# A metaformer layer on one core: the gate's columns centred once, a negated maximum, and scatters in pairs

## The chip, the cores and the metric

The kernel runs on one core of a Trainium2 chip. The metric is the device time of one execution in microseconds (us). Before the change three runs took 4786.3, 4798.8 and 4800.9 us, median 4798.8. The core has TensorE (PE, matmuls and transposes; PEld is its loading of weights), VectorE (DVE), ScalarE (ACT) and GpSimd (POOL); SyncE (SP) issues most of the transfers. Each engine runs its own instruction list in order, and they wait for each other by semaphores.

## What is computed

One layer over 8 images of 64x64 tokens with 256 channels: a normalisation, an attention that goes first along the rows and then along the columns of each image, a depthwise convolution of the values (lepe), and a mixture of 8 experts, in which each token goes to the one that its gate prefers.

```python
h  = _ln_c(x)
x2 = x + (attention(h) + lepe) @ Wo.T + bo        # x2: tokens of the gate and the experts
t  = _ln_t(x2)                                    # (x2 - mean) / sqrt(var + 1e-5), over 256 channels
logits = t @ gate_w + gate_b
probs  = softmax(logits); idx = argmax(probs); prb = probs[idx]
pos    = (cumsum(one_hot(idx)) * one_hot(idx)).sum(-1) - 1     # place in the expert's queue, up to a capacity
out    = x2 + expert[idx](t) * prb                # tokens over the capacity get 0
```

The gate is a matrix of 256 x 8. Subtracting a token's mean and then multiplying by the gate is the same as multiplying the token by a gate whose every column has had its own mean over the 256 rows taken off; the division by the deviation can then follow the product.

## The kernel before

The program has four stages, one behind the other. **Rows** (`by_rows`, to about 1296 us): normalise, q, k and v by matmuls, attention along the rows. **Convolution** (to 1689 us). **Columns** (`by_columns`, to 2876 us): attention along the columns, output projection, x2, the gate, and beside it the routing of the image before. **Experts** (from 3011 us): chunks of 512 tokens through the two matrices of an expert, w1 and w2.

Rows and columns go in steps: 16 of 4 lines (256 tokens) to an image, 128 in all. A step s works on several tiles of different age at once: `s.plus(-3)` is the tile of three steps ago. In image 0 and in image 7 the steps are written out, between them a hardware loop runs one image per turn, with the 16 steps of an image unrolled in it. POOL and SP have all steps written out.

In a step s of the columns PE does the scores of tile s (L608), transposes the attention output o of s-3 (L717) and the normalised token tile hn of s-5 (L640), transposes the weights of s-1 (L620, behind `o_done`), multiplies y of s-3 (L733), the gate of s-5 (L746), the values of s-1 (L632). DVE divides the output of s-2 by its sums (`normalised`, L1018 and L1020, ends with `o_done`), adds the mask to the scores of s (L1006), takes their maximum (L1011), changes its sign (L1012, for the bias of ACT's exponentials, L831), writes hn of s-4 (`centred`, L1043: minus the mean, times `rstd`), adds x2 of s-3 (L1171, behind y), takes its statistics (L1035, L1038), and adds the gate's bias to the logits of s-5 (L1028). `soft`, with L1006 to L1012, is used by the rows stage too.

POOL turns variances into `rstd` (L1365, L1368), copies q and k of the next step (L1418), adds lepe to o (L1426) and scatters routing entries: an image has 4096 tokens, 32 to a partition, and one indirect transfer (L1374) writes the entries of 128 tokens (their number and probability) to their slots in a table in device memory. The routing of image i runs on DVE in steps 7 to 12 of image i+1, a part each (`SHIFT` to `SUMS`); its last part, `slots`, waits for `r_free`, which POOL gives when the 32 scatters of the image before have landed (`slots_written`). POOL then scatters from step 13 on, three transfers a step. What is left of image 6 behind the last step goes in one go, then the 32 of image 7. SP loads the next image's q and k (4 MB each) in step 3 of an image.

The lines of this section are those of the kernel before; with the change the same code stands some ten lines lower.

Of the kernel before, what the change touches and what calls it, by code (L numbers as in the profile page):

```python
# [15 lines left out]
P = 128  # L16
# [95 lines left out]
def metaformer_kernel(nc, x, mask_h, mask_w, wqT, bq, wkT, bk, wvT, bv, bands, blepe, woT, bo,  # L112
# [43 lines left out]
    with ExitStack() as ctx:  # L156
# [49 lines left out]
        with ExitStack() as attention:  # L206
# [57 lines left out]
            hn = sba("hn", [P, 2, TT, C])  # L264
# [66 lines left out]
        stat2, eps2, rstd2, hn_ready = sem("stat2"), sem("eps2"), sem("rstd2"), sem("hn_ready")  # L331
# [25 lines left out]
        SCATTER_FIRST, SCATTER_EACH = 13, 3  # L357
# [233 lines left out]
        def _(pe):  # L591
# [5 lines left out]

            def scores(turn, q, k):
# [109 lines left out]
            def by_columns(s):  # L708
# [10 lines left out]
                q = s.plus(-5)  # L719
                if q.valid:  # L720
                    need(pe, hn_ready, q.index + 1)
                    need(pe, hT_done, q.index)
                    four_transposes(ps_p[2], hn[:, q.par]).then_inc(hT_ready, 1)
# [12 lines left out]
                q = s.plus(-5)  # L736
# [82 lines left out]
        def _(act):  # L819
# [89 lines left out]
            def by_columns(s):  # L909
# [7 lines left out]
                q = s.plus(-5)  # L917
# [44 lines left out]
        def _(dve):  # L962
# [16 lines left out]

            dve.wait_ge(r_ready, 5)  # L980
# [21 lines left out]
            def soft(turn, m, sc, mx):  # L1002
# [8 lines left out]
                link(nc.vector.tensor_reduce(mx[:, :], sc[:, :, :], AX_X, ALU.max))  # L1011
                nc.vector.tensor_scalar(mx[:, :], mx[:, :], -1.0, None, ALU.mult).then_inc(mx_done, 1)  # L1012
# [12 lines left out]
            def logits(q):  # L1025
                need(dve, g_ready, q.index + 1)
                need(dve, lg_stored[q.par], 32 * q.turn)
                nc.vector.tensor_tensor(  # L1028
                    lg_st[:, q.par], ps_p[3][:, 0:TT * E].rearrange("p (t e) -> p t e", t=TT),
                    gb_sb[:, :].unsqueeze(1).broadcast_to([P, TT, E]), ALU.add).then_inc(lg_ready, 1)  # L1030
# [122 lines left out]
            def by_columns(s):  # L1153
# [7 lines left out]
                q = s.plus(-4)  # L1161
                if q.valid:
                    need(dve, rstd2, q.index + 1)
                    need(dve, hT_ready, q.index - 1)
                    centred(hn[:, q.par], x2_st[:, q.par], 1, TT, hn_ready)
                q = s.plus(-3)
                if q.valid:
                    need(dve, xr_load[q.par], 16 * (q.turn + 1))
                    need(dve, x2_stored[q.par], 32 * q.turn)
                    need(dve, y_ready, q.index + 1)  # L1170
# [4 lines left out]
                    stats(x2_st[:, q.par], 1, TT, stat2)  # L1175
                q = s.plus(-5)
                if q.valid:
                    logits(q)
                if s.follows:
# [9 lines left out]
                    if s.s == SUMS:  # L1189
                        slots(i)  # L1190
# [135 lines left out]
        def _(pool):  # L1326
# [80 lines left out]
            def by_columns(s):  # L1407
                q = s.plus(-4)
                if q.valid:
                    inverse_deviation(1, TT, stat2, q.index, 1e-5, eps2, rstd2)  # L1410
# [168 lines left out]
```

## Time and profile before

| | us |
|---|---|
| three runs | 4786.3, 4798.8, 4800.9 (median 4798.8) |
| the profiled execution, whole | 4784.6 |
| its span, first to last instruction | 4782.9 |
| rows stage, 128 steps | 30 to 1296 |
| convolution | 1296 to 1689 |
| columns stage, 128 steps | 1689 to 2876 |
| end of the routing, start of the experts | 2876 to 3011 |
| experts | 3011 to 4783 |

A profile comes from one execution. The span lies 1.7 us under that execution's own time, and that execution lies 14.2 us under the median of the three runs. Busy time of an engine is an average over a stretch; what a step waits for is read from the timeline of the step. Start and length are us from the span's start; "mean ns" and min/median/max are durations of one instruction. "Idle before" is the time for which the engine stood still ahead of an instruction, with what released it; "issue" there means that nothing in the profile explains it.

### The profile page before, as it was taken

Reading aid. Unit: us, or ns where it says so; the run is one execution under the profiler, and the core shown is the slowest. Engines: PE = TensorE matmul, PEld = TensorE weight load, DVE = VectorE, ACT = ScalarE, POOL = GpSimd, SP = SyncE. Lnnn points to the kernel's source line nnn. Section 1 sums busy time; section 2 is a strip of 40 time slices with the busy share of each in tenths; the row PEclk is TensorE's granted clock in tenths of the full one; section 3 lists DMA queues with packets and bytes.
Section 4 is the critical chain, followed back from the end, with each engine's and each line's share of the span. In section 5 each row is a group of like instructions: output and inputs, shape, how many; then the busy total and the mean of one; then the engine's idle time right before and its main releaser. Section 6 shows DMA issues by size and latency. Waiting matters only on the chain.

```text
span 4782.9 us, 136864 instructions
## 1 busy us (share of the span) xinstructions
PE 4197.8 (88%) x53840; PEld 3759.2 (79%) x53840; DVE 3331.5 (70%) x6277; ACT 2617.9 (55%) x6569; POOL 2172.8 (45%) x2266
## 2 busy tenths in 40 slices
PE   6999999999798858887888782899999999999996
PEld 5878778878687758777777772788888898988996
DVE  5677667767533347888878893677777777777776
ACT  4767667767633247665666661444444454444443
POOL 2222222222100035666767677455555565655665
PEclk9999999999899979888889896899999999999998
DMA  6777767777679986556665553132222313132000
GB/s 177 208 203 206 201 196 203 203 200 208 174 170 296 281 241 206 174 127 181 190 182 146 161 127 108 29 109 78 78 79 75 108 45 115 43 112 103 10 0 1
DMA packets 834038, 687.87 MB, mean 144 GB/s; under 512 B 385464, under 2 KB 790352, under 8 KB 825024
## 3 DMA queue, kind: packets, MB, share of 16 engines
q1 hardware_dynamic: 738656, 510.49, 37.8%
q0 software_dynamic: 60000, 127.81, 7.9%
q10 hardware_dynamic: 34816, 41.95, 3.7%
q8 instruction: 365, 5.98, 0.6%
q14 instruction: 201, 1.65, 0.1%
HBM read 637.40 MB, written 292.67 MB: 194 GB/s over the span
## 4 chain that ended last, share of the span: by engine, by line
PE 59%; DVE 10%; issue 9%; DMA 8%; POOL 6%; ACT 4%; SPq 2%; DVEq 0%; ACTq 0%; POOLq 0%
PE ps_t L808 12%; PE ps_s L791 11%; PE ps_p L668 9%; PE ps_s L608 4%; PE ps_p L675 4%; PE ps_t L620 4%; DMA tok_g<-slot_table,slots_of 3%; PE ps_p L701 3%; PE ps_p L733 3%; PE ps_p L640 2%; ACT r_q L862 2%; POOL slot_table L1374 2%; PE ps_s L701 2%; PE ps_t L701 1%; PE ps_t L632 1%
## 5 line engine op out<-in xcount | busy, mean ns | idle before, releaser
L808 PE MATMUL ps_t<-w2x,h_high 128*128 128x256 f32 x4544 | 848.4, 288 | 29.6 <-DVE h_low L1272 29.6
L808 PEld LDWEIGHTS ps_t<-w2x,h_high 128*128 128x128 f32 x4544 | 720.6, 194 | 42.5 <-DVE h_low L1272 36.2
L808 PE MATMUL ps_t<-w2x,h_low 128*128 128x256 f32 x2272 | 648.0, 285 | 0.0
L950 ACT ACTIVATE h_raw<-ps_s,w1x 128x512 f32<-128x512 f32 x568 | 392.0, 690 | 451.6 <-PE ps_s L791 435.3
L791 PE MATMUL ps_s<-fT_high,w1x 128*128 128x512 f32 x2272 | 619.5, 394 | 7.1 <-DMA w1x<-w_halves,weights_of 3.9
L1272 DVE TENSOR_TENSOR h_low<-h_raw,h_high 128x512 fp32r<-128x512 f32 x568 | 383.1, 687 | 338.5 <-ACT h_high L953 338.5
L831 ACT ACTIVATE c_ex<-c_sc,c_max 128x64 f32<-128x64 f32 x2048 | 502.7, 335 | 74.3 <-DVE c_max L1012 73.8
L831 ACT ACTIVATE r_ex<-r_sc,r_max 128x64 f32<-128x64 f32 x2048 | 502.9, 334 | 43.3 <-DVE r_max L1012 40.6
L791 PEld LDWEIGHTS ps_s<-fT_high,w1x 128*128 128x128 f32 x2272 | 423.2, 189 | 101.6 <-issue 8.4
L1464 POOL DMA_INDIRECT xg<-out,tok_g x300 | 316.6, 1055 | 406.3 <-DVE yo L1260 218.8
L1389 POOL TENSOR_TENSOR xb_st<-x_in,bo_sb 128x512 f32<-128x512 f32 x128 | 164.2, 1283 | 637.9 <-DMA x_in<-in_x 637.9
L808 PEld LDWEIGHTS ps_t<-w2x,h_low 128*128 128x128 f32 x2272 | 440.3, 194 | 0.0
L1006 DVE TENSOR_TENSOR r_sc<-ps_s,masks 128x1024 f32<-128x1024 f32 x128 | 156.7, 1225 | 336.9 <-PE ps_s L608 336.9
L953 ACT ACTIVATE h_high<-h_raw 128x512 fp32r<-128x512 f32 x568 | 359.0, 632 | 18.0
L939 ACT ACTIVATE fT_high<-ps_p 128x512 fp32r<-128x512 f32 x144 | 78.4, 596 | 528.6 <-PE ps_p L773 528.6
L791 PE MATMUL ps_s<-fT_low,w1x 128*128 128x512 f32 x1136 | 356.2, 395 | 0.0
L1511 POOL DMA_INDIRECT out<-yo,tok_s x284 | 289.1, 1018 | 86.6 <-issue 86.6
L1418 POOL COPY c_q<-big 128x512 f32<-128x512 f32 x128 | 139.7, 1091 | 371.8 <-issue 370.2
L668 PE MATMUL ps_p<-xnT,wq_sb 128*128 128x256 f32 x1024 | 255.3, 393 | 49.2 <-ACT r_q L862 46.7
L1365 POOL TENSOR_SCALAR veps<-mv 128x2 f32<-128x2 f32 x256 | 62.3, 243 | 514.8 <-DVE mv L1038 501.9
L1374 POOL DMA_INDIRECT slot_table<-r_pair,r_slot_i x256 | 258.0, 1008 | 78.9 <-issue 75.2
L733 PE MATMUL ps_p<-wo_sb,oT_sb 128*128 128x256 f32 x1024 | 271.0, 413 | 0.6 <-ACT oT_sb L914 0.6
(169 smaller groups left out, 9464.6 us busy)
## 6 DMA issues: line engine op xcount, KB each, us to landing
band<-in_bands ACTq DMA_DIRECT2D x128, 320.0 KB, 5.5
v_rows<-v_st SPq DMA_DIRECT2D x256, 132.0 KB, 2.9
v_in<-v_rows SPq DMA_DIRECT2D x128, 264.0 KB
x_in<-in_x SPq DMA_DIRECT2D x128, 256.0 KB, 4.1
xb_rows<-xb_st SPq DMA_DIRECT2D x256, 128.0 KB, 3.5
q_cols<-r_q SPq DMA_DIRECT2D x128, 256.0 KB, 3.0
k_cols<-r_k SPq DMA_DIRECT2D x128, 256.0 KB, 3.6
lepe_rows<-big SPq DMA_DIRECT2D x64, 512.0 KB, 9.4
```

The source lines that it names most:

```text
L668: last = nc.tensor.matmul(ps_p[bank][:, ST * m:ST * m + ST], wt[:, c, P * m:P * m + P], xnT[:, c, :], start=(c == 0), stop=(c == KC - 1))
L701: last = nc.tensor.matmul(bank[:, :, to], band[:, g % T_RING, ch % GROUP, P * (BLOCKS - 1 - blk):P * (BLOCKS - blk)], v_ch[:, :, of], star ...
L733: last = nc.tensor.matmul(ps_p[1][:, C * t:C * t + C], oT_sb[:, e, P * t:P * t + P], wo_sb[:, e, :], start=(e == 0), stop=(e == 1))
L791: last = nc.tensor.matmul(ps_s[:, f % 2, :], w1_hl[par][w_][:, c, P * f:P * f + P], x_[:, c, :], start=(k == 0), stop=(k == 3 * KC - 1))
L808: last = nc.tensor.matmul(ps_t[:, C * i:C * i + C], x_[:, f, rows], w2_hl[par][w_][:, f, :], start=(k == 0), stop=(k == 3 * FB - 1))
L831: last = nc.scalar.activation(ex[:, line, :], sc[:, line, :], ACT.Exp, bias=mx[:, line:line + 1])
L950: nc.scalar.activation(h_raw[:, f, :], ps_s[:, f % 2, :], ACT.Relu, bias=b1_sb[par][:, f:f + 1]).then_inc(relu_done, 1)
L953: nc.scalar.activation(h_high[:, f, :], h_raw[:, f, :], ACT.Copy).then_inc(h_high_done, 1)
L1272: nc.vector.tensor_tensor(h_low[:, f, :], h_raw[:, f, :], h_high[:, f, :].bitcast(F32), ALU.subtract).then_inc(h_low_done, 1)
L1374: nc.gpsimd.indirect_dma_start(out=slot_t, out_offset=bass.IndirectOffsetOnAxis(ap=r_slot_i[:, t:t + 1], axis=0), in_=r_pair[:, t, :], in_ ...
L1464: nc.gpsimd.indirect_dma_start(out=xg[n % RING][:, i, :], out_offset=None, in_=out_t, in_offset=bass.IndirectOffsetOnAxis(ap=tok_g[:, n % ...
L1511: nc.gpsimd.indirect_dma_start(out=out_t, out_offset=bass.IndirectOffsetOnAxis(ap=tok_s[:, par, i:i + 1], axis=0), in_=yo[par][:, i, :], i ...
```

## The change

Three edits, and what they entail:

- The gate works on x2. At the start PE multiplies a matrix of ones by the gate, which gives each column's sum in every partition, and DVE takes 1/256 of it off the gate. In a step PE transposes x2 itself, one step earlier (s-4) than it did hn, and the gate follows in that step. DVE multiplies the products by `rstd` and adds the bias, by one operation for each of the two halves of a tile, right behind `soft`; hn, its buffer and its semaphore go. `rstd` now has two buffers in the columns stage, by the parity of the step.
- `tensor_reduce` writes the maximum with its sign changed, so that L1012 goes, in both stages.
- `SCATTER_EACH` is 2 in place of 3: all 16 steps from step 13 on scatter. Of image 6, 16 transfers are left behind the last step where 8 were.

```diff
-        SCATTER_FIRST, SCATTER_EACH = 13, 3
+        SCATTER_FIRST, SCATTER_EACH = 13, 2
...
+            for c in range(KC):
+                last = nc.tensor.matmul(ps_p[0][:, 0:E], ones[:, :], gw_sb[:, c, :], start=(c == 0), stop=(c == KC - 1))
+            last.then_inc(gate_sums, 1)
+            pe.wait_ge(gate_centred, 1)
...
-                q = s.plus(-5)
-                if q.valid:
-                    need(pe, hn_ready, q.index + 1)
+                q = s.plus(-4)
+                if q.valid:
+                    need(pe, x2_ready, q.index + 1)
                     need(pe, hT_done, q.index)
-                    four_transposes(ps_p[2], hn[:, q.par]).then_inc(hT_ready, 1)
+                    four_transposes(ps_p[2], x2_st[:, q.par]).then_inc(hT_ready, 1)
...
-                q = s.plus(-5)
+                q = s.plus(-4)
                 if q.valid:
                     need(pe, hT_done, q.index + 1)
                     need(pe, lg_ready, q.index)
...
+            dve.wait_ge(gate_sums, 1)
+            nc.vector.scalar_tensor_tensor(gw_sb[:, :, :], ps_p[0][:, 0:E].unsqueeze(1).broadcast_to([P, KC, E]),
+                                           -1.0 / C, gw_sb[:, :, :], ALU.mult, ALU.add).then_inc(gate_centred, 1)
...
-                link(nc.vector.tensor_reduce(mx[:, :], sc[:, :, :], AX_X, ALU.max))
-                nc.vector.tensor_scalar(mx[:, :], mx[:, :], -1.0, None, ALU.mult).then_inc(mx_done, 1)
+                nc.vector.tensor_reduce(mx[:, :], sc[:, :, :], AX_X, ALU.max, negate=True).then_inc(mx_done, 1)
...
                 need(dve, g_ready, q.index + 1)
+                need(dve, rstd2, q.index + 1)
                 need(dve, lg_stored[q.par], 32 * q.turn)
-                nc.vector.tensor_tensor(
-                    lg_st[:, q.par], ps_p[3][:, 0:TT * E].rearrange("p (t e) -> p t e", t=TT),
-                    gb_sb[:, :].unsqueeze(1).broadcast_to([P, TT, E]), ALU.add).then_inc(lg_ready, 1)
+                settle(dve)
+                for t in range(TT):
+                    last = nc.vector.scalar_tensor_tensor(lg_st[:, q.par, t, :], ps_p[3][:, E * t:E * t + E],
+                                                          rstd[:, q.par, t:t + 1], gb_sb[:, :], ALU.mult, ALU.add)
+                last.then_inc(lg_ready, 1)
...
-                q = s.plus(-4)
-                if q.valid:
-                    need(dve, rstd2, q.index + 1)
-                    need(dve, hT_ready, q.index - 1)
-                    centred(hn[:, q.par], x2_st[:, q.par], 1, TT, hn_ready)
+                q = s.plus(-5)
+                if q.valid:
+                    logits(q)
                 q = s.plus(-3)
                 if q.valid:
+                    need(dve, hT_ready, q.index - 1)
...
-                q = s.plus(-5)
-                if q.valid:
-                    logits(q)
...
                     if s.s == SUMS:
+                        need(dve, g_ready, s.index - 3)
                         slots(i)
```

On DVE, the last step in the loop of the columns, from the maximum to the end of the step. The names are outputs, then inputs; c_max is the maximum, x_st is x2, lg_st the logits. Before:

```order
L1011 TENSOR_REDUCE c_max<-c_sc 128x16 [waits s_taken]
L1012 TENSOR_SCALAR c_max<-c_max 128x16 [waits vector_chain]
...
L81 ISA [waits rstd2]
L1043 TENSOR_SCALAR hn<-x_st,mv,rstd 128x256 [waits hT_ready]
L1043 TENSOR_SCALAR hn<-x_st,mv,rstd 128x256
...
L1171 TENSOR_TENSOR x_st<-ps_p,x_r 128x512 [waits y_ready]
...
L1035 BN_STATS stat<-x_st 128x6 [waits x2_ready]
L1035 BN_STATS stat<-x_st 128x6
...
L1028 TENSOR_TENSOR lg_st<-ps_p,gb_sb 128x16 [waits lg_stored0]
```

And now:

```order
L1021 TENSOR_REDUCE c_max<-c_sc 128x16 [waits s_taken]
...
L81 ISA [waits rstd2]
L1040 SCALAR_TENSOR_TENSOR lg_st<-ps_p,rstd,gb_sb 128x8 [waits lg_stored0]
L1040 SCALAR_TENSOR_TENSOR lg_st<-ps_p,rstd,gb_sb 128x8
...
L81 ISA [waits hT_ready]
L1182 TENSOR_TENSOR x_st<-ps_p,x_r 128x512 [waits y_ready]
...
L1047 BN_STATS stat<-x_st 128x6 [waits x2_ready]
L1047 BN_STATS stat<-x_st 128x6
```

The logits stand where the sign change and hn stood, and wait for rstd2 there; x2 of the step now also waits for the transposes (hT_ready), and the statistics end the step.

On PE, the same step, each group's first instruction with its waits (o is the attention output, c_ex the exponentials, hT_sb the transposed tile of the gate). Before:

```order
L608 MATMUL ps_s<-c_k,c_q 64x64 [waits s_taken]
...
L717 MATMUL ps_p<-ident,o 128x128 [waits oT_done,lepe_added]
...
L640 MATMUL ps_p<-ident,hn 128x128 [waits hT_done,hn_ready]
...
L620 MATMUL ps_t<-ident,c_ex 128x128 [waits o_done,e_ready]
...
L733 MATMUL ps_p<-wo_sb,oT_sb 128x256 [waits x2_ready,oT_done]
...
L746 MATMUL ps_p<-gw_sb,hT_sb 128x8 [waits lg_ready,hT_done]
...
L632 MATMUL ps_t<-v_in,c_exT 64x33 [waits v1_load0,eT_done]
```

And now:

```order
L614 MATMUL ps_s<-c_k,c_q 64x64 [waits s_taken]
...
L723 MATMUL ps_p<-ident,o 128x128 [waits oT_done,lepe_added]
...
L646 MATMUL ps_p<-ident,x_st 128x128 [waits hT_done,x2_ready]
...
L626 MATMUL ps_t<-ident,c_ex 128x128 [waits o_done,e_ready]
...
L739 MATMUL ps_p<-wo_sb,oT_sb 128x256 [waits x2_ready,oT_done]
...
L752 MATMUL ps_p<-gw_sb,hT_sb 128x8 [waits lg_ready,hT_done]
...
L638 MATMUL ps_t<-v_in,c_exT 64x33 [waits v1_load0,eT_done]
```

The order on PE stays; the second group of transposes waits for x2_ready in place of hn_ready, and the gate's wait for lg_ready, word for word the same, now asks for logits that DVE writes in the same step.

## Rows read from the trace of the kernel before

**Rows 1.** The head of the page.
```profile
span 4782.9 us, 136864 instructions
```

**Rows 2.** Stretches: length, PE, PEld, DVE, ACT, POOL busy (instructions), clock, DMA, GB/s.
```profile
1689.00:2876.00 1187.00, 950.54 (x20173) 873.87 (x20166) 951.86 (x1952) 761.00 (x2414) 747.15 (x823) 0.88 0.61 172
```

**Rows 3.** Stretches of the columns, L1012 alone: length, busy (its count), clock, DMA, GB/s.
```profile
1772.40:1813.80 41.40, 1.86 (x6) 1.00 0.61 156
1984.70:2008.10 23.40, 1.24 (x3) 1.00 0.51 120
2008.10:2042.70 34.60, 1.15 (x3) 0.75 0.94 333
2042.70:2069.80 27.10, 1.29 (x3) 0.94 0.51 125
2069.80:2111.60 41.80, 0.98 (x4) 0.86 0.47 123
...
2746.20:2820.00 73.80, 8.48 (x9) 0.98 0.54 133
```

**Rows 4.** Three of these stretches with all engines, columns as in rows 2.
```profile
1772.40:1813.80 41.40, 41.08 (x964) 38.41 (x964) 38.37 (x85) 36.37 (x115) 25.69 (x31) 1.00 0.61 156
...
2042.70:2069.80 27.10, 23.57 (x489) 21.20 (x487) 24.72 (x45) 19.28 (x59) 22.16 (x26) 0.94 0.51 125
...
2746.20:2820.00 73.80, 64.47 (x1443) 58.60 (x1442) 71.74 (x129) 54.29 (x173) 62.88 (x70) 0.98 0.54 133
```

**Rows 5.** Timeline of DVE: start, length, operation, [idle before it and releaser].
```profile
2037.01 0.69 DVE L1171 TENSOR_TENSOR x_st<-ps_p,x_r 128x512 f32<-128x512 f32 x1 [10.21 <-DMA x_r<-xb_rows]
```

**Rows 6.** Timeline of POOL, one round of a step with scatters.
```profile
2731.90 1.11 POOL L1374 DMA_INDIRECT slot_table<-r_pair,r_slot_i  x1 [0.18 <-issue]
...
2734.61 0.97 POOL L1374 DMA_INDIRECT slot_table<-r_pair,r_slot_i  x1 [0.30 <-issue]
2735.60 0.25 POOL L1365 TENSOR_SCALAR veps<-mv 128x2 f32<-128x2 f32 x1
...
2740.16 1.06 POOL L1374 DMA_INDIRECT slot_table<-r_pair,r_slot_i  x1 [0.17 <-issue]
```

**Rows 7.** Groups by line, columns stage: count | busy us, mean ns | idle before.
```profile
L1043 DVE TENSOR_SCALAR hn<-x_st,mv,rstd 128x256 f32<-128x256 f32 x246 | 138.6, 604 | 11.6 <-POOL rstd L1368 10.3
...
L1012 DVE TENSOR_SCALAR c_max<-c_max 128x16 f32<-128x16 f32 x128 | 51.6, 403 | 4.4
...
L1028 DVE TENSOR_TENSOR lg_st<-ps_p,gb_sb 128x16 f32<-128x16 f32 x122 | 20.5, 168 | 0.3 <-issue 0.2
```

**Rows 8.** L1012 in the rows stage (min/median/max ns), and that stage's chain.
```profile
L1012 DVE TENSOR_SCALAR r_max<-r_max x128: 174/174/1291, 49.6 to 1296.2; 128x16 f32<-128x16 f32 x128
...
by line: PE ps_p L668 34.0%; PE ps_p L675 16.0%; PE ps_s L608 11.4%; PE ps_t L620 9.5%; issue 7.5%; ACT r_q L862 7.1%; PE ps_p L640 5.6%; ACT r_ex L831 3.9%; DVE r_sc L1006 1.2%; DVE r_max L1011 1.2%; DVE r_max L1012 1.1%; PE ps_t L632 0.8%
```

**Rows 9.** Timelines of DVE and PE in step 10 of image 2.
```profile
2078.06 1.22 DVE L1011 TENSOR_REDUCE c_max<-c_sc 128x16 f32<-128x1024 f32 x1
...
2079.52 0.73 DVE L1043 TENSOR_SCALAR hn<-x_st,mv,rstd 128x256 f32<-128x256 f32 x2
2080.18 0.68 DVE L1171 TENSOR_TENSOR x_st<-ps_p,x_r 128x512 f32<-128x512 f32 x1
...
2079.75 0.95 PE L746 MATMUL ps_p<-gw_sb,hT_sb 128*128 128x8 f32 x8
```

**Rows 10.** The SCALAR_TENSOR_TENSOR of the routing (min/median/max ns).
```profile
L1072 DVE SCALAR_TENSOR_TENSOR r_oh<-r_cum,r_eq x8: 616/618/619, 1932.4 to 2913.2; 128x256 f32<-128x256 f32 x8
```

**Rows 11.** Timeline of POOL behind the last step.
```profile
2914.37 0.98 POOL L1374 DMA_INDIRECT slot_table<-r_pair,r_slot_i  x1 [0.30 <-issue]
2915.66 0.97 POOL L1374 DMA_INDIRECT slot_table<-r_pair,r_slot_i  x1 [0.30 <-issue]
2920.36 0.97 POOL L1374 DMA_INDIRECT slot_table<-r_pair,r_slot_i  x1 [3.72 <-DVE r_pair L1100]
...
2971.02 1.04 POOL L1454 DMA_INDIRECT tok_g<-slot_table,slots_of  x1 [2.11 <-DMA slot_table<-r_pair,r_slot_i]
```

More of the change, by code:

```diff
@@ L263, in metaformer_kernel @@
             x2_st = sba("x2_st", [P, 2, TT, C])
-            hn = sba("hn", [P, 2, TT, C])
             oT_sb = sba("oT_sb", [P, 2, ST])
@@ L330, in metaformer_kernel @@
         oT_ready, oT_done, y_ready, x2_ready = sem("oT_ready"), sem("oT_done"), sem("y_ready"), sem("x2_ready")
-        stat2, eps2, rstd2, hn_ready = sem("stat2"), sem("eps2"), sem("rstd2"), sem("hn_ready")
+        stat2, eps2, rstd2 = sem("stat2"), sem("eps2"), sem("rstd2")
+        gate_sums, gate_centred = sem("gate_sums"), sem("gate_centred")
         hT_ready, hT_done, g_ready, lg_ready = sem("hT_ready"), sem("hT_done"), sem("g_ready"), sem("lg_ready")
@@ L916, in by_columns @@
                                          ).then_inc(oT_done, 1)
-                q = s.plus(-5)
+                q = s.plus(-4)
                 if q.valid:
@@ L1174, in by_columns @@
                     dve.wait_ge(x2_ready, q.index + 1)
-                    stats(x2_st[:, q.par], 1, TT, stat2)
-                q = s.plus(-5)
-                if q.valid:
-                    logits(q)
+                    stats(x2_st[:, q.par], q.par, TT, stat2)
                 if s.follows:
@@ L1409, in by_columns @@
                 if q.valid:
-                    inverse_deviation(1, TT, stat2, q.index, 1e-5, eps2, rstd2)
+                    inverse_deviation(q.par, TT, stat2, q.index, 1e-5, eps2, rstd2)
                 q = s.plus(1)
```

## The prediction

> **What bounds the kernel now.** I read the page's head first: the span is 4782.9 us [rows 1], the time of the run that was profiled 4784.6. Then the stages: the columns stage takes 1187 us for 128 steps, and no engine fills it: PE is busy 951, DVE 952, POOL 747, at a granted clock of 0.88 [rows 2]. So it has to be cut by kind of step. Every step has one L1012, so its count behind a stretch is the number of steps in it [rows 3]; what the engines did in three of these stretches stands in [rows 4]:
>
> - Six plain steps of image 0, with no scatter anywhere: 41.4 us, 6.9 each. PE is busy 41.08 of them. PE is the floor of a step.
> - Steps 0 to 2 of image 2: 23.4 us, 7.8 each.
> - Steps 3 to 5 of image 2: 34.6 us, clock 0.75. SP loads the next image here, 8 MB, and L1171 then stands 10.21 us for x_r behind it [rows 5]. The transfer sets these steps.
> - Steps 6 to 8 of image 2: 27.1 us, 9.0 each; PE is busy 23.57.
> - Steps 9 to 12 (DVE routes the image before): 41.8 us, 10.5 each.
> - Steps 0 to 8 of image 7, which has no image to load: 73.8 us, 8.2 each; DVE is busy 71.74, PE 64.47.
>
> Why 8.2 where PE needs 6.9? POOL's round in such a step goes from the first scatter at 2731.90 to the next first one at 2740.16 [rows 6], 8.26 us with no wait for data; the three scatters take 3.70 of them. DVE looks full too, but two of its operations are stretched: hn (L1043) has a mean of 604 ns and the sign change (L1012) one of 403 [rows 7], where the usual L1012 of the rows stage takes 174 [rows 8]. Both read and write SBUF while POOL copies. So where it scatters POOL sets the pace, and part of DVE's busy time is waiting for it.
>
> **The change, part by part.**
>
> *Two scatters in place of three.* One scatter to the next is 1.29 us [rows 11], so POOL's round falls from 8.26 to 6.97, about PE's 6.9. I take 7.1 for a step in which both are near their limit. Image 7, steps 0 to 8: 73.8 - 9 x 7.1 = 9.9; PE's own 64.47 bounds it at 9.3, and I take **9.3**. Steps 6 to 8 of images 2 to 6: 27.1 against 21.3 at 7.1 each gives 5.8; but their clock is 0.94, and if PE keeps its 23.57 it is 3.5. I take 5.0, nearer the first, as PE's idle time here came from POOL: 5 x 5.0 = **25**. Steps 3 to 5: nothing, the transfer ends them whatever goes before. Steps 0 to 2: 0.2 an image, **1**; what PE lacks there isn't POOL's doing. Steps 13 to 15 hold the seam of the loop: nothing. Steps 8 to 12 now scatter too, 2.6 us of POOL each; the four from 9 on last 10.5, and POOL's round with two scatters is 7.0. POOL's wait for an image's last scatters moves from step 7 to step 12. Such a wait took 2.11 us at the end [rows 11]; behind it stands step 13 of POOL, and DVE's slots wait for its release; with 10.5 against 7.0 + 2.1 it is covered, and without that cover it costs 2 us in six images, 12.
>
> *hn and the sign change leave DVE.* That is 2 x 604 + 403 = 1.61 us a step, 206 us in all. Most of it was cover: DVE did it while PE went through the weights and y. In step 10 of image 2 PE goes on from y to the gate (L746) at 2079.75, hn runs from 2079.52 to 2080.25 and L1171 starts at 2080.18 [rows 9]. Without hn L1171 starts at most 0.4 sooner, since it needs y. The logits move into that hole and leave the tail of the step, 0.17 [rows 7]. I take 0.3 for a routing step, 1.2 an image, over seven images **8**. In plain steps PE is the floor: 0.
>
> *Logits.* Two SCALAR_TENSOR_TENSOR of 128x8 replace one addition of 128x16. The trace has none of this size. The nearest rows are the addition it replaces, 168 ns [rows 7], and the same operation on 128x256, 618 ns [rows 10]: the pair costs 0.17 (both together as one) to 1.24; I take 2 x 0.17 = 0.34, by the row that is nearest in size. It lies ahead of y, hidden. But it brings a wait: PE's gate now needs the logits of the tile before from DVE's same step, where it had a step of slack. In that step 10 the maximum ends at 2079.28, the logits would end at 2079.65, and PE's gate began at 2079.75 [rows 9]. Behind the gate PE queues the values and the next scores, for which DVE waits. I charge 0 and keep 0.1 a step, 13 us, for the range.
>
> *The transposes of x2 a step earlier.* As many operations as before; x2 is ready in DVE's step before, and PE has values, scores and four transposes to do ahead of them. DVE's new wait for them ahead of L1171 asks for a tile two steps old. SP's queue keeps its order, and the logits are stored where they were. 0.
>
> *The sign change in the rows stage.* soft() is shared. The chain there is PE's, with the 174 ns of L1012 covered mostly; but some L1012 last up to 1291, and 1.1% of the chain over 1190 us, 13 us, lies on it [rows 8]. Between 0 and 13; I take **6**, as part of what is saved becomes PE's next wait.
>
> *The end.* The scatters of image 6 start in step 125. Eight more of the 32 now fall behind the last step, 8 x 1.29 = 10.3 us of POOL. Their last one starts at 2915.66, and POOL's next work waits 3.72 us for DVE's r_pair, which waits for them [rows 11]: on the path. But POOL had hardly a gap in these steps before, and from step 125 on it has the same 32 to do; lost is only what it idles in shorter rounds. Between 0 and 10.3; I take **+2**. The two matmuls and the DVE operation at the start lie under the first load: 0.
>
> **Sum:** 9.3 + 25 + 1 + 8 + 6 - 2 = 47 us, from 4784.6 to 4737.6. The median of the runs shown, 4798.8, is 14.2 above the profiled run; the same gain on it gives **4751**, my forecast.
>
> **Rivals.**
>
> *A. Hidden anyway.* Steps 6 to 8 gain 3.5 x 5 = 17, image 7 gives 9, the routing and rows stages nothing, the end costs its full 10, the gate its 13: 17 + 9 - 10 - 13 = 3, 4796. For it: PE is within 15% of these steps, and PE's floor stays. Against: the rounds of POOL at 8.2 are real, and nothing else fills them.
>
> *B. Slower: the gate waits for the logits.* If each new operation costs the 0.62 of L1072, the pair takes 1.24 and PE stands 0.9 us in every step in which it starts level with DVE, some 100 of 128: 90 - 47 = 43 slower, 4842. It decides from 0.5 us a step on. For it: it is a row of this very operation. Against: that row has 32 times the elements.
>
> *C. Larger.* If POOL's round falls clear below PE's, steps 0 to 2 and 6 to 8 run at 6.9: 23.4 + 27.1 - 41.4 = 9.1 an image, 45; image 7 gives 73.8 - 62.1 = 11.7, the rows stage 13, routing 8: 78, or 4721. Beside it: the Trainium skill (SBUF — State Buffer, section "SBUF: two separate sides") says that a DVE operation that uses both ports keeps GpSimd from writing DMA descriptors, so that a short transfer lasts several times as long beside it; by that, scatters would themselves shorten once hn is gone. The trace doesn't agree: amid hn a scatter takes 0.97 to 1.11 [rows 6], and the last ones with no hn near take 0.97 [rows 11].
>
> That the change isn't what it says is excluded by the order of the instructions: no hn, no L1012, scatters in pairs.
>
> **Chances.** Forecast 0.63, A 0.18, B 0.09, C 0.10. A measurement of this kernel tells about 0.3%, 14 us, from no change. So faster 0.73 (forecast and C), within 0.18, slower 0.09. The range reaches over C's 4721, with some room for the spread of the runs before (14.6), and to A's 4796: 4713 to 4796.
>
> **What would show it.** Steps 0 to 8 of image 7 in 64 to 65 us, with POOL's round near 7; steps 6 to 8 in 21 to 23.5; steps 3 to 5 as they were; routing steps 0.3 shorter, with more of L1171's wait for y; a pair of logits near 0.34 us and no wait of PE for it above 0.1; the end about 2 us longer. It is wrong if PE's gate waits for the logits, if steps 9 to 12 grow because POOL scatters there now, or if DVE stands at r_free in step 12.

## The result and the profile after

The changed kernel takes 4776.1 us in the median of 20 runs (4767.7 to 4786.4), the kernel before 4790.9 beside it (20 runs, 4781.8 to 4803.0): a ratio of 0.997, interval 0.9961 to 0.9978. It is faster by some 15 us, a third of the 47 that I forecast. The profiled run took 4775.9 us, 8.7 under that of before.

The head of its page, against [rows 1]:
```profile
span 4774.2 us, 136617 instructions
```
Stretches of the changed kernel: length, PE, PEld, DVE, ACT, POOL busy (instructions), clock, DMA, GB/s. First the columns [rows 2], then steps 0 to 2, 3 to 5, 6 to 8 and 9 to 12 of image 2 and steps 0 to 8 of image 7 [rows 3, 4]:
```profile
1683.70:2863.10 1179.40, 954.60 (x20185) 880.63 (x20179) 794.73 (x1701) 757.03 (x2415) 740.57 (x821) 0.88 0.61 173
1985.00:2009.10 24.10, 22.84 (x485) 21.30 (x485) 17.08 (x38) 18.60 (x58) 16.27 (x19) 0.93 0.44 104
2009.10:2045.10 36.00, 25.51 (x474) 23.82 (x473) 17.19 (x38) 17.30 (x57) 17.27 (x21) 0.72 0.94 333
2045.10:2069.50 24.40, 22.30 (x490) 20.76 (x489) 17.73 (x39) 18.81 (x59) 21.65 (x25) 1.00 0.56 144
2069.50:2110.80 41.30, 30.92 (x642) 27.98 (x641) 33.84 (x76) 23.36 (x77) 26.29 (x29) 0.87 0.46 114
2743.20:2808.90 65.70, 63.02 (x1444) 58.34 (x1443) 51.36 (x112) 54.39 (x173) 56.82 (x63) 1.00 0.59 149
```
DVE lost 157 us of work in the columns, the stage lost 7.6. Image 7 is as forecast, 73.8 to 65.7. Steps 6 to 8 lost 2.7 where I had 5.0; steps 3 to 5, charged nothing, grew by 1.4.

The same for all images, in us, from one profile each; a step runs from the end of DVE's reduction to its maximum (L1011 before, L1021 after) to the end of the next step's. Kernels of the experiments stand beside it:

| kernel | rows stage | image 0 | images 1-6, steps 0-2 | 3-5 | 6-8 | 9-12 | 13-15 | image 7, 0-8 | 9 on |
|---|---|---|---|---|---|---|---|---|---|
| before | 1246.5 | 146.8 | 137.8 | 206.0 | 156.7 | 251.3 | 158.5 | 73.9 | 55.8 |
| after | 1240.9 | 149.6 | 142.0 | 217.9 | 143.1 | 243.9 | 162.9 | 65.7 | 54.2 |
| four buffers (e1) | 1238.8 | 150.0 | 136.7 | 208.0 | 143.0 | 242.3 | 163.4 | 66.8 | 52.0 |
| three scatters (e2) | 1239.1 | 149.4 | 141.0 | 214.2 | 143.8 | 253.1 | 166.7 | 71.6 | 56.7 |
| before, two scatters (e3) | 1249.8 | 147.6 | 133.3 | 209.2 | 148.4 | 251.1 | 156.0 | 64.0 | 54.1 |
| before, negated alone (e6) | 1242.0 | 150.6 | 138.0 | 205.3 | 154.1 | 250.1 | 163.0 | 71.0 | 54.4 |
| gate behind the values (e7) | 1239.7 | 153.7 | 144.1 | 217.0 | 150.0 | 246.8 | 161.7 | 70.7 | 53.7 |
| load in parts (e4) | 1239.1 | 145.2 | 138.3 | 136.6 | 150.7 | 252.2 | 166.3 | 65.2 | 54.3 |

From the last maximum to the experts' start it is 135.4 us before and 138.8 after. The convolution, on which no edit bears, varies over the profiles of this study from 386.9 to 396.5, so a difference under some 5 us in one cell tells little by itself. Four kernels were profiled twice (the changed one, e1, e2 and e10, again as r1 to r4): their cells differ by up to 4.0 us, in steps 9 to 12 by up to 6.7.

What is new stands in the waits of the columns (engine, tile, line <- what it waited for: us in total, times, longest):
```profile
DVE lg_st L1040 <- DMA gate_logits<-lg_st: 62.7, 6, 11.2
...
PE ps_s L614 <- issue: 54.1, 44, 4.3
PE ps_p L752 <- DVE lg_st L1040: 46.9, 6, 8.2
```
Six waits of DVE's logits for the store of earlier logits, one in step 5 of each of images 1 to 6, and six of PE's gate for those logits. This is step 5 of image 2: SP's queue, then DVE, then PE.
```profile
2010.01 0.60 SPq L512 DMA_DIRECT2D big<-q_cols  x1
2010.66 0.47 SPq L512 DMA_DIRECT2D big<-k_cols  x1
...
2013.05 1.25 SPq L573 DMA_DIRECT2D gate_logits<-lg_st  x2
```
```profile
2025.13 1.22 DVE L1021 TENSOR_REDUCE c_max<-c_sc 128x16 f32<-128x1024 f32 x1
2036.31 0.36 DVE L1040 SCALAR_TENSOR_TENSOR lg_st<-ps_p,rstd,gb_sb 128x8 f32<-128x8 f32 x2 [9.96 <-DMA gate_logits<-lg_st]
2037.84 0.69 DVE L1182 TENSOR_TENSOR x_st<-ps_p,x_r 128x512 f32<-128x512 f32 x1 [1.17 <-DMA x_r<-xb_rows]
...
2040.60 0.26 DVE L1027 RECIPROCAL c_rec<-ps_t 128x16 f32<-128x16 f32 x1 [1.00 <-PE ps_t L638]
```
```profile
2036.82 1.85 PE L752 MATMUL ps_p<-gw_sb,hT_sb 128*128 128x8 f32 x8 [7.29 <-DVE lg_st L1040]
2038.60 1.94 PE L638 MATMUL ps_t<-v_in,c_exT 64*64 64x33 f32 x64
2040.46 1.77 PE L614 MATMUL ps_s<-c_k,c_q 32*64 32x64 f32 x56
```
The logits' store, 8 KB, is issued 2.4 us behind the 8 MB load of the next image, on the same queue, and DVE's wait for it ends 23 us later. Before, the logits stood behind L1171, whose wait for x_r [rows 5] was already over by then, and the gate asked for the logits of a step earlier. Now both stand in the wait, and the gate comes behind it, ahead of the values and the next scores. In the kernel before, PE did the gate within the wait and started the values as soon as they were there:
```profile
2029.25 0.95 PE L746 MATMUL ps_p<-gw_sb,hT_sb 128*128 128x8 f32 x8
2036.13 1.93 PE L632 MATMUL ps_t<-v_in,c_exT 64*64 64x33 f32 x64 [5.93 <-DMA v_in<-v_rows]
```
Behind the wait the gate is also twice as long, 1.85 us for 0.95: the granted clock is 0.50 there, after some 7 us in which PE stood, where it was 1.00 at 2029.25 in the kernel before.

### The profile page after: what moved, and what is told of

It reads as the page before. It is cut to its first block, busy times and chain, and to the rows that moved or that the text cites. A ratio compares the mean times of both kernels' runs of the same rounds, so it can differ in the third digit from the quotient of the medians.

```text
span 4774.2 us, 136617 instructions
## 1 busy us (share of the span) xinstructions
PE 4194.1 (88%) x53844; PEld 3767.3 (79%) x53844; DVE 3123.4 (65%) x5894; ACT 2610.1 (55%) x6569; POOL 2166.5 (45%) x2266
## 4 chain that ended last, share of the span: by engine, by line
PE 67%; DMA 8%; issue 8%; DVE 6%; POOL 4%; ACT 3%; SPq 2%; ACTq 0%; POOLq 0%; DVEq 0%
PE ps_t L814 12%; PE ps_s L797 11%; PE ps_p L674 10%; PE ps_s L614 5%; PE ps_t L626 5%; PE ps_p L681 5%; PE ps_p L739 4%; DMA tok_g<-slot_table,slots_of 3%; PE ps_p L707 3%; PE ps_p L646 2%; DMA gate_logits<-lg_st 2%; PE ps_t L638 2%; ACT r_q L868 2%; PE ps_s L707 2%; PE ps_t L707 2%
## 5 line engine op out<-in xcount | busy, mean ns | idle before, releaser
L1016 DVE TENSOR_TENSOR r_sc<-ps_s,masks 128x1024 f32<-128x1024 f32 x128 | 156.7, 1225 | 391.1 <-PE ps_s L614 391.1
L844 ACT ACTIVATE r_exT<-ps_t 128x1024 f32<-128x1024 f32 x128 | 131.1, 1024 | 267.5 <-PE ps_t L626 267.5
```

## The experiments

**Four buffers for the logits (e1).**
```diff
-lg_st = sba("lg_st", [P, 2, TT, E])
+lg_st = sba("lg_st", [P, 4, TT, E])
...
-need(dve, lg_stored[q.par], 32 * q.turn)
+need(dve, lg_stored[q.s % 4], 32 * (q.b * (STEPS // 4) + q.s // 4))
```


> The changed kernel with the logits' tile lg_st four deep instead of two, so that a tile's logits no longer need the store of the tile two before. Theory (the store queued behind the image's 8 MB holds up DVE's logits, then PE's gate, then the values behind it): the six waits of the logits in step 5, 62.7 us in sum, vanish, PE's gate starts without the 46.9 us of waits for the logits, and steps 3 to 5 of images 1 to 6 go back from 217.9 to about 206 us. The profiled time falls by about 12 us, from 4776 to 4764, ratio to the kernel before 0.9945. Rival (the transfer alone sets these steps, and the wait for the store only stands where the wait for x_r stood): steps 3 to 5 stay within 3 us of 217.9 in sum, the time stays at 4776, ratio 0.997.

4756.3 us, ratio 0.993 (0.9917 to 0.9943): 20 us under the changed kernel where 12 were expected. The waits are gone, and in step 5 of image 2 the gate is done ahead of the values, inside the wait for the transfer:
```profile
2028.18 0.95 PE L752 MATMUL ps_p<-gw_sb,hT_sb 128*128 128x8 f32 x8
2036.79 1.93 PE L638 MATMUL ps_t<-v_in,c_exT 64*64 64x33 f32 x64 [7.66 <-DMA v_in<-v_rows]
2038.65 1.98 PE L614 MATMUL ps_s<-c_k,c_q 32*64 32x64 f32 x64
```
Over six images, counted from the issue of the load, the values start 26.8 us behind it before, 28.6 after, 26.9 here; the maximum of step 6 is ready at 33.5, 35.1 and 33.6. So the transfer still ends the wait at the same point, and what stands behind it on PE grew by 1.6 us, about the gate. Steps 3 to 5 take 208.0 in place of 217.9.

**The parts by themselves (e2, e3, e6).** The first edit in the changed kernel is e2, its reverse in the kernel before e3, the second in the kernel before e6.
```diff
-SCATTER_FIRST, SCATTER_EACH = 13, 2
+SCATTER_FIRST, SCATTER_EACH = 13, 3
```
```diff
-link(nc.vector.tensor_reduce(mx[:, :], sc[:, :, :], AX_X, ALU.max))
-nc.vector.tensor_scalar(mx[:, :], mx[:, :], -1.0, None, ALU.mult).then_inc(mx_done, 1)
+nc.vector.tensor_reduce(mx[:, :], sc[:, :, :], AX_X, ALU.max, negate=True).then_inc(mx_done, 1)
```


> The changed kernel with three scatters a step as before the change; the centred weights, the later logits and the negated maximum stay. Theory (POOL's round set the pace where it scattered): the stretch of steps 0 to 8 of image 7 goes back to 71 to 74 us and steps 6 to 8 of images 1 to 6 from 143 to 155 or so; the rows stage keeps its 6 us; steps 3 to 5 keep their extra 12 us; time about 4776 + 10 + 13 = 4799, ratio 1.00 or a little over it. Rival (DVE was the full engine there, 71.74 us busy of 73.8, and it was hn and the sign change that freed it): these steps stay near 65 and 143 us, and the time stays within 5 us of 4776.

4783.8 us, ratio 0.9982 (0.9972 to 0.9991). Image 7 goes back to 71.6, as the theory had it, but steps 6 to 8 stay at 143.8, as the rival had it. That looks as if hn's going, as much as the scatters, had freed the step; but e10 and r4 below, with three scatters and without the wait for the store, take 153.9 and 152.9 there, so the 143.8 owes something to the wait.

> The kernel before with two scatters a step in place of three and nothing else. Theory (POOL's round set the pace, the logits' wait behind the load comes with the other part of the change): steps 0 to 8 of image 7 fall to about 66 us, steps 6 to 8 of images 1 to 6 to about 143 from 156.7, steps 3 to 5 stay at 206, the rows stage stays at 1246.6, the end grows by 3: about 20 us faster than before, 4765 for a profiled run, ratio 0.996. Rival (DVE was the bound, POOL only looked full): no change, ratio 1.000, image 7 at 72 to 74 us.

4765.2 us, ratio 0.9949 (0.9936 to 0.9962): the pairs of scatters alone gain more than the whole change. Image 7 falls to 64.0, steps 6 to 8 to 148.4.

> The kernel before with the maximum negated in the reduction, so without the sign change, and nothing else. Theory (as predicted for the rows stage): the rows stage falls from 1246.5 to about 1241; in the columns DVE has 0.17 to 0.40 us less in each step, which is worth nothing where POOL's round or the image load sets the pace and 0.2 in the routing steps 9 to 12: 5 us; together 8 to 12 us, time 4777 to 4781, ratio 0.998. Rival (the rows stage's 5 us came from another part of the change, or the sign change was covered there): under 3 us in all, ratio 1.000.

4784.0 us, ratio 0.9978 (0.9966 to 0.9990), as expected, and the rows stage falls by 4.5. Over all profiles it takes 1246.5 to 1253.6 us in the four kernels without the negation and 1238.5 to 1242.9 in the others. So negation and pairs of scatters gain some 11 and 24 us by themselves, and together with the gate's part only 15. Negation with the gate's part (e2, 0.9982) is no better than negation alone: the gate's part, with its wait, gains nothing.

**The gate behind the values (e7).** PE's gate and values change places in by_columns; two buffers as in the change.
```diff
+q = s.plus(-1)
+if q.valid:
+    need(pe, v1_load[q.par], 16 * (q.turn + 1))
+    values(LAST + q.index, c_exT, v1_in[:, q.par])
 q = s.plus(-4)
 if q.valid:
     need(pe, hT_done, q.index + 1)
     need(pe, lg_ready, q.index)
...
     last.then_inc(g_ready, 1)
-q = s.plus(-1)
-if q.valid:
-    need(pe, v1_load[q.par], 16 * (q.turn + 1))
-    values(LAST + q.index, c_exT, v1_in[:, q.par])
```

> The changed kernel with PE's gate moved behind the values in each columns step (with the routing sums that go with it); lg_st stays two deep, so DVE still stands for the logits' store in step 5. It tells whether it was PE's gate ahead of the values that cost the 20 us which e1_logit_bufs gave back, or DVE's own stand. Theory (the gate): the values of step 5 start as soon as v1 is there, steps 3 to 5 of images 1 to 6 fall from 217.9 to 206 to 210, time 4756 to 4762, ratio to the kernel before 0.993. Rival (DVE's stand, which holds x2 and through it the end of the step): 4776, ratio 0.997, or more, as the logits of every step then come later on PE.

4790.1 us, ratio 0.9989 (0.9977 to 1.0001), if anything slower than the change: the theory fell, and the rival's 0.997 or more came. The values now start as early as in the kernel before (26.8 us behind the issue of the load), and still nothing is gained, since the gate then stands ahead of the next scores, for which DVE's next maximum waits:
```profile
2038.02 1.93 PE L638 MATMUL ps_t<-v_in,c_exT 64*64 64x33 f32 x64 [8.86 <-DMA v_in<-v_rows]
2039.88 1.87 PE L756 MATMUL ps_p<-gw_sb,hT_sb 128*128 128x8 f32 x8
2041.69 1.99 PE L614 MATMUL ps_s<-c_k,c_q 32*64 32x64 f32 x64
```
In either order the gate is work that could be done within the wait and is done behind it; only freeing the logits (e1) puts it back.

**Buffers and scatters crossed, on one chip (e10, r1 to r4).** The same edits; e10 and r4 have both.

> e1_logit_bufs with three scatters a step. Beside e1_logit_bufs it shows what the pairs of scatters are worth when nothing waits for the logits' store, beside e2_three_scatters what that wait costs with three. Theory (the wait costs the same 12 to 20 us whatever the scatters): 4783.8 - 15 = 4769, steps 3 to 5 near 206, and the pairs are worth 4769 - 4756 = 13 us, mostly in image 7 and in the routing steps, little in steps 6 to 8. Rival (with three scatters POOL's round of 8.2 us sets steps 0 to 8, so that the wait is partly covered): under 8 us below e2_three_scatters, 4776 or more.

4797.3 us, ratio 1.0002 (0.9988 to 1.0015): the rival, and more than that. To take it apart from the chip, all four were run on one:

> The changed kernel as it is, beside the next three on one chip. Ratio to the kernel before 0.997, as measured.

> e1_logit_bufs again (lg_st four deep, two scatters), beside the others on one chip. Theory (the wait for the logits' store costs 12 to 20 us): ratio 0.993, 15 to 20 us under r1_after, with steps 3 to 5 near 208. Rival (the first result was a matter of the chip): within 7 us of r1_after.

> e2_three_scatters again (two buffers, three scatters). Ratio 0.998, 5 to 10 us over r1_after. If the half clock rules, its time in the columns lies 10 to 20 us over that of r1_after.

> e10_four_deep_three again (four buffers, three scatters). Theory (the wait costs alike whatever the scatters, and 13 us over e2_three_scatters was the chip): 8 us or more under r3_three. Rival (with three scatters POOL needs that wait to catch up, and without it PE stands for POOL in steps 6 to 8 and goes on at half the clock): at or above r3_three, ratio 1.000, with PE's waits for POOL of some 15 us in steps 6 to 8 of images 1 to 6 and 320 us or more at half the clock.

| | two buffers | four buffers |
|---|---|---|
| two scatters | r1: 4782.4 us, 0.9975 (0.9964 to 0.9985) | r2: 4763.9, 0.9939 (0.9924 to 0.9954) |
| three scatters | r3: 4790.6, 0.9990 (0.9979 to 1.0001) | r4: 4798.4, 1.0004 (0.9994 to 1.0014) |

The first finding holds: with two scatters the wait costs 18.5 us. With three, taking it away gains nothing and seems to lose 8 (the intervals just overlap; e10 against e2 points the same way), though steps 3 to 5 gain there as well (213.5 to 208.8). PE's waits for POOL's copies tell why, r3 first, then r4:
```profile
PE ps_s L614 <- POOL c_k L1427: 2.8, 2, 2.0
```
```profile
PE ps_s L614 <- POOL c_k L1427: 25.8, 17, 3.7
```
15.5 of these 25.8 us lie in steps 6 to 8 of images 1 to 6 (0.8 in r3; 15.6 in e10). So it is as r4's rival had it: the stand in step 5 was the time in which POOL caught up with its three scatters. PE's clock goes with it: 328 us of the columns at half the clock in r4, 278 in r3. It doesn't rule alone, though: r1 has 300 and is 8 us faster than r3, where r3's expectation had 10 to 20 us less in r1. (The granted clock has two levels, 1.2 and 2.4 GHz, so the time at the lower one is twice the shortfall of its mean: in the changed kernel 2 x 0.12 x 1179 = 283.)

**More work for PE (e8, e9).** In the changed kernel, and of hn in the kernel before.
```diff
+four_transposes(ps_p[2], x2_st[:, q.par])
 four_transposes(ps_p[2], x2_st[:, q.par]).then_inc(hT_ready, 1)
```


> The changed kernel with the four transposes of x2 (L646, 0.60 us) made twice in every columns step, so PE has 0.6 us more work in each. Theory (after the change PE itself is the floor of the steps without routing): steps 0 to 8 of image 7 grow by nearly all of it, 4.5 to 5.4 us from 65.7, image 0 by 7 to 8, steps 0 to 4, 6 to 8 and 13 to 15 of images 1 to 6 by 0.4 to 0.6 each; in steps 10 and 12, where PE waits 4 us for DVE's routing, nothing: 45 to 55 us in all, time about 4825, ratio 1.007. Rival (POOL or DVE still sets those steps): under 25 us, and no more than the same padding costs the kernel before.

> The kernel before with the four transposes (L640 there, of hn) made twice in every columns step, 0.6 us of PE's time more in each. Theory (POOL's round with three scatters sets the pace where it scatters, PE has room there): steps 0 to 8 of image 7 grow by under 2 us from 73.8 (PE's 64.47 busy becomes 69.9), steps 6 to 8 of images 1 to 6 by under 5 in all, image 0 by 7 to 8; 15 to 30 us in all, time 4806 to 4820, ratio 1.003 to 1.006, so about half of what the same padding costs the changed kernel. Rival (PE was the floor before as well): 45 to 55 us here too, ratio 1.010.

Both theories fell: the work cost the changed kernel 3 us (4779.3; 0.9978, 0.9966 to 0.9989) and the kernel before 6 (4795.8; 1.0013, 1.0002 to 1.0025). One reason is that there was less of it than expected. A row gives the four transposes 0.60 us, 77 in 128 steps, but the next group starts before that row ends. From start to start it is 0.44 us with four and 0.87 with eight, so some 55 us were added; the changed kernel first, then e8:
```profile
2769.85 0.60 PE L646 MATMUL ps_p<-ident,x_st 128*128 128x128 f32 x4
2770.29 1.04 PE L626 MATMUL ps_t<-ident,c_ex 128*128 128x128 f32 x8
```
```profile
2775.65 1.04 PE L646 MATMUL ps_p<-ident,x_st 128*128 128x128 f32 x8
2776.52 1.04 PE L626 MATMUL ps_t<-ident,c_ex 128*128 128x128 f32 x8
```
In the changed kernel image 0 paid for it (149.6 to 156.7; its step 8, in which PE never stands, 6.65 to 7.07), but steps 0 to 8 of image 7 grew by 1.4 alone and images 1 to 6 not at all (909.9 to 904.2). So a PE that the profile shows busy for 63.0 of 65.7 us in image 7 still had room: nine steps at image 0's 6.65 are 59.9. The prediction took PE's busy time for a floor, and it isn't one. The Trainium skill (Perfetto Trace Analysis, section "Identifying the Most-Contended Engine") says that the busy share of matmuls is no good measure of how near TensorE is to its limit; these two runs agree. Part of the work may also have come back through the clock: at half the clock were 240 us in place of 283, and 212 in place of 278. But two profiles of one kernel differ by 17 and 30 us in this (283 and 300, 244 and 274), so how much it was isn't shown.

**The load in parts (e4, e4b, e5, e11).** LOAD_PARTS is 8; load_image loads an eighth of q and of k at a time, in place of all in step 3. e4b is the same edit in the kernel before, e5 and e11 have the four buffers with it, e5 with the load in steps 0 to 7.
```diff
-        need(sp, staged, 2 * STEPS * s.b)
-        load_image(s.b + 1)
+if s.valid and 3 <= s.s < 3 + LOAD_PARTS and s.b + 1 < IMGS:
+    need(sp, staged, 2 * STEPS * s.b)
+    load_image(s.b + 1, s.s - 3, 1)
```


> The changed kernel with the next image's 8 MB of q and k loaded in eight parts, one in each of steps 3 to 10, instead of all in step 3. Theory (one burst on SP's queue holds up every small load and store behind it, and that makes steps 3 to 5 long): the waits for x_r, for v1 and for the logits' store in step 5 vanish; steps 3 to 5 of images 1 to 6 fall from 217.9 to between 130 (7.2 a step, as in image 7) and 160, while steps 6 to 10 grow by up to 1 us each; the time falls by 30 to 80 us, to between 4696 and 4746, ratio 0.980 to 0.991. Rival (the bytes themselves cost the time wherever they are moved): what steps 3 to 5 gain, steps 6 to 10 lose, and the time stays within 10 us of 4776.

4704.3 us, ratio 0.9828 (0.9803 to 0.9852), the fastest version of all, as the theory had it. Steps 3 to 5 fall from 217.9 to 136.6, and in images 1 to 6 no wait for the logits' store or for x_r is left; steps 6 to 12 give 16 us back. Its six runs spread over 37 us (4688.5 to 4725.5), so small differences to it are uncertain.

> The kernel before with the next image's 8 MB loaded in eight parts over steps 3 to 10, as in e4_split_load but without the change. It shows what the change is worth where no burst stands in its way. Theory (each term of the prediction holds where PE has room, and the burst took back what steps 0 to 8 gave): with three scatters a step and hn, steps 3 to 8 stay on POOL's round of 8.2 to 8.9 us, so steps 3 to 5 of images 1 to 6 take 150 to 160 us (136.6 with the change), steps 6 to 8 155 to 165 (150.7); image 7 and the rows stage as in the kernel before: 4704 + 18 + 8 + 9 + 6 - 4 = 4741, ratio to the kernel before 0.989, and the change worth some 37 us here. Rival (the change is worth no more here than with the burst): 4713 to 4720, ratio 0.984.

4726.6 us, ratio 0.9869 (0.9851 to 0.9887), between the two: by the ratios the change is worth some 20 us here, against 15 with the burst, though the intervals just touch. Not in images 1 to 6, though, which take 844.7 us in this kernel and 844.0 in e4, but in image 7 (74.7 to 65.2) and the rows stage (1249.3 to 1239.1).

> The changed kernel with lg_st four deep and the image's 8 MB in eight parts, in steps 0 to 7 (3 to 10 of image 0) and so off the routing steps 9 to 12. Theory: without the burst nothing waits for the logits' store, so the deeper lg_st adds nothing to e4_split_load; what can still come is from steps 8 to 10, which grew there by 1.5 us each against the kernel with four buffers (PE's weights and scores waited there longer for nothing that the profile shows, and DVE for the logits read back): about 6 x 3 = 18 us, less what steps 0 to 2 lose to the load, 4690 to 4704, ratio to the kernel before 0.980. Rival (the load costs 0.5 to 1 us in any step that it stands in): 4704, as e4_split_load.

4720.7 us, ratio 0.9857 (0.9837 to 0.9878): slower than e4 in the median, which neither theory nor rival had, with the two intervals overlapping; steps 0 to 2 take 159.3.

> e4_split_load with lg_st four deep, the load in steps 3 to 10. Theory (no burst, so no wait for the logits' store): the same as e4_split_load, 4704 within 6 us, ratio 0.983; e5_both was slower for where it put the load (steps 0 to 2 grew by 21 us), not for the buffers. Rival (the four buffers cost something of their own, or the store still held the logits behind 1 MB): more than 8 us off 4704.

4726.0 us, ratio 0.9863 (0.9845 to 0.9881), not e4's again: it is 22 us off, as the rival had it, though the two intervals overlap a little. PE's waits for issue in steps 6 to 8 are 26.2 us in place of 21.3. With the same four buffers e5 and e11 take the same time, so the place of the load, which was to explain e5, makes no difference here. Whether the buffers cost something is open.

**Filled waits (e12, e13).** Four more rounds of the four transposes of x2 in steps 10 and 12, ahead of PE's waits for DVE, in e1 and in e4.
```diff
+for _ in range(4 if s.s in (10, 12) and s.follows else 0):
+    four_transposes(ps_p[2], x2_st[:, q.par])
 four_transposes(ps_p[2], x2_st[:, q.par]).then_inc(hT_ready, 1)
```

> e1_logit_bufs with the four transposes of x2 made five times in steps 10 and 12 of images 1 to 7, ahead of where PE waits 3.8 and 4.5 us for DVE: 2.4 us of needless work in each. Theory (PE's clock falls in those waits, and steps 11 and 13 run at half the clock for 1.3 us or more because of it): the granted clock of steps 11 and 13 rises from 0.86 to 0.95 or more, they fall from 9.1 and 8.5 to about 8 and 7.5, steps 10 and 12 stay at 10.5 and 11.8: 7 x 2 = 14 us faster than e1_logit_bufs, ratio to the kernel before 0.990. Rival (the wait is not what sets these steps' clock, or the work goes on the path): steps 11 and 13 stay, steps 10 and 12 grow by up to 2 us each, ratio 0.993 to 0.999.

> e4_split_load with the same filled waits. Theory: 14 us under e4_split_load's ratio of 0.983, so 0.980, and the fastest of all. Rival: 0.983 to 0.988.

4772.8 us (0.9951, 0.9937 to 0.9965) and 4721.9 (0.9841, 0.9827 to 0.9855): no gain over 0.993 and 0.983. In e12 the clock did rise, though less than expected: in steps 9 to 12 of images 1 to 6, 40 us at half the clock in place of 51 (e1) or 64 (r2), and steps 11 and 13 fell from 9.1 and 8.5 to 8.8 and 8.3. But step 12 grew from 11.8 to 12.7. In e13 step 12 grew alike, from 11.7 to 12.8, and step 11 didn't fall (9.1 to 9.3). So needless work is no way to have these steps shorter, and how much of their length the clock makes isn't shown.

## Why the prediction was wrong

**What held.** POOL's round was forecast at 6.97 us for image 7; it is 2757.78 - 2750.83 = 6.95:
```profile
2750.83 1.07 POOL L1383 DMA_INDIRECT slot_table<-r_pair,r_slot_i  x1 [0.17 <-issue]
2752.20 0.98 POOL L1383 DMA_INDIRECT slot_table<-r_pair,r_slot_i  x1 [0.30 <-issue]
...
2757.78 1.07 POOL L1383 DMA_INDIRECT slot_table<-r_pair,r_slot_i  x1 [0.18 <-issue]
```
Steps 0 to 8 of image 7 gained 8.2 for 9.3 (6.1 by r1's profile); that the pairs do this, e3 shows (64.0). The rows stage gained 5.6 for 6, and e6 shows the negation to be the cause. Steps 9 to 12 of images 1 to 6 gained 7.4, and image 7 from step 9 on 1.6, for 8; but by r1's profile steps 9 to 12 gained only 3.3 (248.0), and with three scatters they are 253.1 in e2 and 246.4 in r3, so that neither the size nor the cause is shown. The logits take 0.36 us as a pair, forecast 0.34. The end lost 3.4 for 2.

The scatters did not shorten when hn left, as the rule on SBUF in rival C would have had it: the Trainium skill (SBUF — State Buffer, section "SBUF: two separate sides") is not borne out here, as far as the length of the operation on POOL tells. The groups of the columns, before and after:
```profile
L1374 POOL DMA_INDIRECT slot_table<-r_pair,r_slot_i x199 | 201.8, 1014 | 55.9 <-issue 55.9
```
```profile
L1383 POOL DMA_INDIRECT slot_table<-r_pair,r_slot_i x197 | 201.9, 1025 | 50.8 <-issue 50.8
```
In the kernel before, the 59 scatters beside an hn took 1062 ns in the mean and the other 140 took 994, far from several times as long. It is hn that was stretched, as the prediction read it: 910 ns in the mean beside POOL's copies and additions, 408 beside nothing on POOL and 414 beside scatters alone.

**The step that failed: "Steps 3 to 5: nothing, the transfer ends them whatever goes before."** In images 1 to 6 they grew by 11.9 us. The transfer ends the wait, but not the step: what PE has still to do behind the wait counts in full. Its other half is "SP's queue keeps its order, and the logits are stored where they were. 0." The store stayed where it was, behind the load; the operation that asks for it moved ahead of x2 in DVE's step, and the gate that asks for the logits now wants those of the same step. I looked at this new wait of the gate for the price of the logits, and charged 0 to 0.1 a step; outside these six steps it costs nothing, in them it is 46.9 us long, most of it within the transfer, with 1.6 us of cost each. That PE's gate waits for the logits was also the first sign of being wrong that I had named. e1 and r2 show that the wait for the store is the cause, e7 that the gate costs as much on the other side of the values. e1 and r2 also take 4 to 5 us off steps 0 to 2, which had grown by 4.2 (forecast: 1 less); how the wait reaches into them isn't shown.

**A term that was mis-sized: steps 6 to 8, 5.0 an image.** Images 2 to 6 took 134.6 us there before and 120.2 after: 2.9 an image. (Image 1, 22.1 us before, was short already and 22.9 after.) I took what is left when POOL's wait goes for PE's floor, and asked too little what is late next. It is PE's waits for "issue": 10.6 us in steps 6 to 8 of images 1 to 6, where 2.5 were before; PE waited 16.8 us for DVE there then, and they may have lain in it. Without them, and with nothing else late in their place, 143.1 would be 132.5 by estimate, 24 under before, near the 25 of the sum. The same waits make step 14 longer, 7.1 to 7.9 (all of the growth of steps 13 to 15, which I had at nothing). They seem to have fixed places in PE's order of instructions: after the change they stand in steps 1, 4, 7, 8 and 14 of nearly every image, with four more transposes a step (e8) in 2, 3, 9 and 15, and there steps 6 to 8 take 137.4 us, with 0.6 of such waits, though PE has more to do.

**Sum.** From before to after, in the profiled runs: rows 5.6, images 1 to 6 0.5, image 7 9.8, less image 0's 2.8, the end's 3.4 and some 1 in stages that the change leaves alone: 8.7. Without the wait some two thirds of the forecast gain are reached: r2 lies at 0.9939 and e1 at 0.993, 29 to 34 us, and what lacks to 47 is about the 10 of steps 6 to 8 and the 4 of step 14. The time lies between 4713 and 4796, but that is the width of the range: it reached to rival A, and no sum that I wrote gives 15 us by its own terms. Of the rivals A came nearest, by its 17 for steps 6 to 8 (13.6 measured), but not by its reasons: the rows stage gained, the end lost 3.4 in place of 10, and the gate's cost lies in six steps and not in each. B's price of the logits was far from the 0.36 measured. C's floor of 6.9 was not reached in steps 6 to 8: they took 7.95 each, and would take 7.4 without the waits for issue.

## What to carry to other kernels

When an operation moves forward in its engine's order, go through every wait that it makes, that for its own output buffer's store too, and ask of each whether it is over by then at the new place: a small store behind a large load on the same queue isn't. Work that an engine can do within a long wait is free, and the same work behind it is paid in full, so what holds it back is worth a buffer. The same work is dearer still where the clock has fallen during the wait. And a transfer of 8 MB at once, which others wait behind, was better made in parts: in the kernel before this was worth 62 us, four times the change itself.

## What the runs showed of the hardware

PE's waits for "issue" look like refills of its instructions; that rests on when they end, and no run took the refills away. One of the longest, in step 4 of image 3 of the changed kernel, in PE's timeline, and the DMA queues in the stretch from 2172 to 2176.6:
```profile
2176.43 0.91 PE L614 MATMUL ps_s<-c_k,c_q 32*64 32x64 f32 x20 [3.43 <-issue]
```
```profile
## 3 DMA queue, kind: packets, MB, share of 16 engines
...
q8 instruction: 1, 0.02, 1.5%
```
The one packet of 16 KB on the instruction queue starts at 2173.9 and takes 1.1 us; PE goes on 1.4 us behind its end. Of the 48 such waits over 0.15 us in the columns 43 end 1.2 to 1.6 us behind the landing of such a packet, 50 us in sum. In e8, with more instructions, 39 of 45 do. They are there in the kernel before as well (25 of 36), where some lie hidden in other waits. With the load spread (e4) they fall from 19.2 to 9.1 us in step 4 of images 1 to 6, and grow from 10.6 to 21.3 in steps 6 to 8; whether the load's packets delay them was not tried.

Not foreseen either: PE took in some 55 us of more work for 3 to 6 us.
